# A three-layer field-interaction kernel: x2 summed by GpSimd, six pieces per tile on VectorE, the 0/1 matrix loaded with the fields

### What is the reference?

```python
# inputs (512, 39, 16); f0 (39*39, 128); f1, f2 (128*39, 128)
x0 = xk = inputs
for W in [f0, f1, f2]:
    b, f, d = x0.shape
    g = xk.shape[1]
    z = jnp.einsum('bfd,bgd->bfgd', x0, xk).reshape(b, f * g, d)
    xk = jnp.einsum('bpd,pm->bmd', z, W)
    outs.append(xk)
return jnp.sum(jnp.concatenate(outs, axis=1), axis=-1)      # (512, 384)
```

### What was edited?

GpSimd now also adds `acc` and writes `x2` itself, in all tiles but the last, so `fold` and `finish_x2` leave VectorE there; the sum stands after piece 6 of the next tile. VectorE takes six pieces in every tile (five before in tiles 0, 2, 4 and 6). The 0/1 matrix arrives as 59 columns ahead of the fields in one tensor, in two transfers instead of one for each, and GpSimd casts it into both row ranges in eight operations. ScalarE makes the first `base` copy before the second half of the heads. The idle passes ahead of the first shift go from 40 to 50, and 16 new ones stand between the first five shifts and layer 1.

```diff
-KINDS = ["svsvsvsvsv", "svsvsvsvvv"] * 3 + ["svsvsvsvsv", "ssvsvsvvvv"]
+KINDS = ["svsvsvsvvv"] * (TILES - 1) + ["ssvsvsvvvv"]
-WARM, WARM_LAST, WARM_COLS = 40, 40, 128
+WARM, WARM_MID, WARM_LAST, WARM_COLS = 50, 16, 40, 128
-SEL_BY_DVE = [-1, 0]
-SEL_BY_POOL = [(1, 4), (4, PT)]
+SEL_PARTS = [(-1, 0), (0, 1), (1, 4), (4, PT)]
+X_PARTS = [(0, SEL + N // 2), (SEL + N // 2, SEL + N)]
-SUM_AT = {(2, 0): 0, (3, 0): 1, (4, 0): 2, (5, 0): 3, (6, 0): 4, (7, 0): 5, (7, 9): 6}
-STORE_AT = {(2, 4): 0, (3, 4): 1, (4, 4): 2, (5, 4): 3, (6, 4): 4, (7, 3): 5, (7, 9): 6}
-FOLD_AT = {(j + 1, 1): [j] for j in range(TILES - 2)}
-FOLD_AT[7, 2] = [6]
-FINISH_AT = {(j + 1, 7): [j] for j in range(TILES - 2)}
-FINISH_AT[7, 4] = [6]
+SUM_AT = {(j + 1, 6): j for j in range(TILES - 1)}
+STORE_AT = {(j + 1, 9): j for j in range(TILES - 1)}
...
         def _(sp):
-            sp.dma_start(xrow[:, :], xrows[:, :]).then_inc(x_loaded, 16)
+            c0, c1 = X_PARTS[0]
+            sp.dma_start(xrow[:, c0:c1], xrows[:, c0:c1]).then_inc(x_loaded[0], 16)
...
             keep_warm(vbank[0], WARM)
             for item in SHIFTED[:AHEAD]:
                 shift(*item)
+            keep_warm(Sbank, WARM_MID)
...
-            act.dma_start(selraw[:, :], selects[:, :]).then_inc(sel_loaded, 16)
+            c0, c1 = X_PARTS[1]
+            act.dma_start(xrow[:, c0:c1], xrows[:, c0:c1]).then_inc(x_loaded[1], 16)
...
             head_x(0)
             head_x(1)
+            copy_base(0)
+            act.wait_ge(x_loaded[1], 16)
             head_x(2)
-            copy_base(0)
             head_x(3)
             copy_base(1)
...
-            def fold(j):
+            def fold_last():
+                j = TILES - 1
                 dve.wait_ge(v_ops, V_OPS[V_AT[j, V_OF[j][-1]] + 1])
...
             dve.memset(xhl[F // 32 * 32:REST_ROW, :].bitcast(F32), 0.0).then_inc(gap_ready, 1)
-            dve.wait_ge(sel_loaded, 16)
-            dve.tensor_copy(sel_out(-1, 0), sel_in(-1, 0)).then_inc(sel_dve_ready, 1)
-            dve.tensor_copy(sel_out(0, 1), sel_in(0, 1)).then_inc(sel_dve_ready, 1)
+            dve.memset(sel[F // 32 * 32:REST_ROW, :, :].bitcast(F32), 0.0).then_inc(gap_ready, 1)
...
-                for tile in FOLD_AT.get((j, i), []):
-                    fold(tile)
-                for tile in FINISH_AT.get((j, i), []):
-                    finish_x2(tile)
...
                 pool.tensor_tensor(p[:, 0:HALF], p[:, 0:HALF], p[:, HALF:2 * HALF], ALU.add).then_inc(adds_done[j], 1)
+                pool.wait_ge(adds_done[j], len(adds) + 1)
+                if j == TILES - 1:
+                    pool.tensor_tensor(q[:, :], p[:, 0:M], p[:, M:2 * M], ALU.add).then_inc(q_ready, 1)
+                    return
+                pool.wait_ge(v_ops, V_OPS[V_AT[j, V_OF[j][-1]] + 1])
+                pool.tensor_tensor(p[:, 0:HALF], p[:, 0:HALF], acc[j % 2][:, :], ALU.add).then_inc(adds_done[j], 1)
                 if j >= 2:
 
-                    pool.wait_ge(x2_ready, j - 1)
-                pool.wait_ge(adds_done[j], len(adds) + 1)
-                pool.tensor_tensor(q[j % 2][:, :], p[:, 0:M], p[:, M:2 * M], ALU.add).then_inc(q_ready, 1)
+                    pool.wait_ge(S_full, j - 1)
+                pool.wait_ge(adds_done[j], len(adds) + 2)
+                pool.tensor_tensor(x2[j % 2][:, :], p[:, 0:M], p[:, M:2 * M], ALU.add).then_inc(x2_ready, 1)
...
-            pool.wait_ge(sel_loaded, 16)
-            for t0, t1 in SEL_BY_POOL:
-                pool.tensor_copy(sel_out(t0, t1), sel_in(t0, t1)).then_inc(sel_pool_ready, 1)
+            pool.wait_ge(gap_ready, 2)
+            pool.wait_ge(x_loaded[0], 16)
+            pool.wait_ge(zeros_ready, 1)
+            for part, (t0, t1) in enumerate(SEL_PARTS):
+                if part:
+                    pool.wait_ge(sel_ready, 2 * part)
+                pool.tensor_copy(sel_out(0, t0, t1), sel_in(t0, t1)).then_inc(sel_ready, 1)
+                pool.wait_ge(sel_ready, 2 * part + 1)
+                pool.tensor_copy(sel_out(REST_ROW, t0, t1), sel_in(t0, t1)).then_inc(sel_ready, 1)
```

More of the change, by code:

```diff
@@ L94, in rows_of, with cin @@
     return F * min(SPT, SHIFTS - SPT * t)
-def cin(nc, xrows, selects, xcols, xdiag, w0, w1, w2, y12t, y3):
+def cin(nc, xrows, xcols, xdiag, w0, w1, w2, y12t, y3):
     with ExitStack() as ctx:
@@ L106, in sem @@
             return ctx.enter_context(nc.semaphore(name))
-        xrow = sb("xrow", [F, N])
+        xrow = sb("xrow", [F, SEL + N])
         xhl = sb("xhl", [ROWS_HL, N], F32R)
-        selraw = sb("selraw", [ROWS_HL, SEL])
         sel = sb("sel", [ROWS_HL, PT + 1, ROWS], F32R)
@@ L127, in cin @@
         first_group = sb("first_group", [P, GF * M])
-        q = [sb(f"q{i}", [P, M]) for i in range(2)]
+        q = sb("q", [P, M])
         x2 = [sb(f"x2{i}", [P, M]) for i in range(2)]
@@ L150, in cin @@
         table_ready = sem("table_ready")
-        x_loaded = sem("x_loaded")
-        sel_loaded = sem("sel_loaded")
+        x_loaded = [sem(f"x_loaded{i}") for i in range(len(X_PARTS))]
         gap_ready = sem("gap_ready")
@@ L155, in cin @@
         rest_ready = sem("rest_ready")
-        sel_dve_ready = sem("sel_dve_ready")
-        sel_pool_ready = sem("sel_pool_ready")
+        sel_ready = sem("sel_ready")
         shift_full = sem("shift_full")
@@ L177, in cin @@
         first_sum_ready = sem("first_sum_ready")
-        sum_ready = sem("sum_ready")
+        fold_ready = sem("fold_ready")
+        last_x2_ready = sem("last_x2_ready")
         adds_done = [sem(f"adds_done{j}") for j in range(TILES)]
@@ L206, in sel_in, with sel_out @@
         def sel_in(t0, t1):
-            pitch = [SEL, ROWS_HL]
+            pitch = [SEL + N, F]
             if t0 < 0:
-                return bass.AP(selraw, 0, [pitch, [0, SPT], [1, F]])
-            return bass.AP(selraw, SPT * t0, [pitch, [SPT, t1 - t0], [1, SPT], [1, F]])
-        def sel_out(t0, t1):
+                return bass.AP(xrow, 0, [pitch, [0, SPT], [1, F]])
+            return bass.AP(xrow, SPT * t0, [pitch, [SPT, t1 - t0], [1, SPT], [1, F]])
+        def sel_out(row, t0, t1):
             if t0 < 0:
-                return sel[:, 0, :].rearrange("p (s f) -> p s f", f=F)
-            return sel[:, t0 + 1:t1 + 1, :].rearrange("p t (s f) -> p t s f", f=F)
+                return sel[row:row + F, 0, :].rearrange("p (s f) -> p s f", f=F)
+            return sel[row:row + F, t0 + 1:t1 + 1, :].rearrange("p t (s f) -> p t s f", f=F)
         block = ctx.enter_context(nc.Block())
@@ L249, in shift @@
                     pe.wait_ge(rest_ready, (k + 1) * HEADS // NB)
[L250 to L253, removed]
+                if k == 0 and t in [a for a, _ in SEL_PARTS]:
+                    pe.wait_ge(sel_ready, 2 * ([a for a, _ in SEL_PARTS].index(t) + 1))
                 if u >= len(shift_banks):
@@ L304, in sum_d @@
             def sum_d(j):
-                pe.wait_ge(x2_ready, j + 1)
+                if j == TILES - 1:
+                    pe.wait_ge(last_x2_ready, 1)
+                else:
+                    pe.wait_ge(x2_ready, j + 1)
                 if j == 0:
@@ L370, in head_x @@
                 at = slice(part * HW, (part + 1) * HW)
-                act.activation(xhl[0:F, at], xrow[:, at], ACT.Copy).then_inc(head_ready, 1)
+                act.activation(xhl[0:F, at], xrow[:, SEL + part * HW:SEL + (part + 1) * HW], ACT.Copy).then_inc(head_ready, 1)
             def copy_base(k):
@@ L392, in wait_until_free @@
                 if j >= 2 and g == len(S_OF[j - 2]) - 1:
-                    act.wait_ge(q_ready, j - 1)
+                    act.wait_ge(x2_ready, j - 1)
                 elif j >= 2 and g < len(S_OF[j - 2]):
@@ L419, in _ @@
             act.wait_ge(gap_ready, 1)
-            act.wait_ge(x_loaded, 16)
+            act.wait_ge(x_loaded[0], 16)
             head_x(0)
             head_x(1)
+            copy_base(0)
+            act.wait_ge(x_loaded[1], 16)
             head_x(2)
-            copy_base(0)
             head_x(3)
@@ L448, in rest_x @@
                 dve.wait_ge(head_ready, part + 1)
-                dve.tensor_tensor(xhl[REST_ROW:ROWS_HL, at], xrow[:, at], xhl[0:F, at].bitcast(F32),
+                dve.tensor_tensor(xhl[REST_ROW:ROWS_HL, at], xrow[:, SEL + part * HW:SEL + (part + 1) * HW], xhl[0:F, at].bitcast(F32),
                                   ALU.subtract).then_inc(rest_ready, 1)
@@ L483, in scale_and_sum @@
                 if i == V_OF[j][0] and j >= 2:
-                    dve.wait_ge(sum_ready, j - 1)
+                    dve.wait_ge(x2_ready, j - 1)
                 if i == V_OF[j][0] and j in A_TILES:
@@ L505, in scale_and_sum @@
                     op.then_inc(v_ops, 1)
-            def fold(j):
+            def fold_last():
+                j = TILES - 1
                 dve.wait_ge(v_ops, V_OPS[V_AT[j, V_OF[j][-1]] + 1])
-                if j >= 2:
-                    dve.wait_ge(S_full, j - 1)
+                dve.wait_ge(S_full, j - 1)
```

(44 more changed lines are left out.)

### What did one profiled run look like?

The page is one execution under the profiler, slowest core; times in us unless marked ns, Lnnn a source line. Parts: engine busy times, 40 slices in busy tenths (PEclk is TensorE's granted clock), DMA queues, the critical chain, the costliest instruction groups (busy, mean ns, idle before and its releaser), DMA issues.

```text
span 102.9 us, 1728 instructions; the slowest of 8 cores (100.6 to 102.9 us)
## 1 busy us (share of the span) xinstructions
PE 90.7 (88%) x538; PEld 67.1 (65%) x538; DVE 73.2 (71%) x215; ACT 54.2 (53%) x175; POOL 61.8 (60%) x65
## 2 busy tenths in 40 slices
PE   6913999999999999799899899899899985998970
PEld 6901545455488888588688688678678854867760
DVE  3095725667448889999968998968991867699402
ACT  5403692050088888449849449849442693761210
POOL 1094199995006899818878927886934188486000
PEclk9997559999999999999999999999999999999999
DMA  2899999999700000000000000000000000000000
GB/s 62 217 225 265 322 334 336 306 330 320 269 0 6 3 3 0 0 0 13 0 0 0 6 0 0 3 0 3 0 0 6 0 0 10 0 0 0 0 19 6
DMA packets 3573, 7.89 MB, mean 77 GB/s; under 512 B 773, under 2 KB 1221, under 8 KB 3436
## 3 DMA queue, kind: packets, MB, share of 16 engines
q1 hardware_dynamic: 3460, 7.76, 25.0%
q10 hardware_dynamic: 104, 0.02, 0.1%
HBM read 7.68 MB, written 0.10 MB: 76 GB/s over the span
## 4 chain that ended last, share of the span: by engine, by line
PE 61%; DVE 25%; DMA 4%; issue 4%; ACT 4%; DVEq 0%; ACTq 0%
DVE acc L504 10%; PE l1bank L270 8%; DVE x L518 7%; PE Sbank L270 6%; PE vbank L300 6%; PE vbank L302 5%; PE vbank L301 5%; PE l1bank L335 5%; PE sbank L296 4%; PE sbank L298 4%; PE sbank L297 4%; DMA selraw<-selects 4%; PE Sbank L315 4%; DVE xhl L449 3%; PE sbank L261 2%
## 5 line engine op out<-in xcount | busy, mean ns | idle before, releaser
L411 ACT ACTIVATE prod<-sbank,xcol 128x128 f32<-128x128 f32 x144 | 41.1, 368 | 20.2 <-PE sbank L298 17.3
L574 POOL TENSOR_TENSOR prod<-prod,prod 128x512 f32<-128x512 f32 x28 | 36.1, 1288 | 22.7 <-ACT prod L411 19.9
L504 DVE SCALAR_TENSOR_TENSOR acc<-vbank,xcol,acc 128x128 f32<-128x128 f32 x152 | 42.4, 341 | 4.9 <-PE vbank L302 4.7
L300 PE MATMUL vbank<-w1h,x1l 128*128 128x512 f32 (+1 forms) x37 | 15.4, 417 | 0.5 <-DVE acc L504 0.5
L302 PE MATMUL vbank<-w1l,x1h 128*128 128x512 f32 (+1 forms) x37 | 14.1, 380 | 0.0
L301 PE MATMUL vbank<-w1h,x1h 128*128 128x512 f32 (+1 forms) x37 | 14.0, 379 | 0.0
L564 POOL TENSOR_TENSOR w1l<-w1raw,w1h 128x512 fp32r<-128x512 f32 (+1 forms) x10 | 12.2, 1248 | 3.0 <-ACT w1h L367 2.9
L296 PE MATMUL sbank<-w1h,x1h 128*128 128x512 f32 x33 | 13.4, 406 | 0.0
L298 PE MATMUL sbank<-w1h,x1l 128*128 128x512 f32 x33 | 12.9, 392 | 0.0
L297 PE MATMUL sbank<-w1l,x1h 128*128 128x512 f32 x33 | 12.8, 389 | 0.0
L497 DVE TENSOR_SCALAR acc<-vbank,xcol 128x128 f32<-128x128 f32 x16 | 4.8, 343 | 6.6 <-PE vbank L302 5.0
(11 more groups left out here) (61 smaller groups left out, 111.5 us busy)
## 6 DMA issues: line engine op xcount, KB each, us to landing
w1raw<-w SPq DMA_DIRECT2D x9, 256.0 KB, 8.4
w2raw<-w SPq DMA_DIRECT2D x4, 512.0 KB, 14.0
xd<-xdiag SPq DMA_DIRECT2D x1, 1280.0 KB, 11.8
w0pair<-w SPq DMA_DIRECT2D x3, 256.0 KB, 5.0
w2raw<-w SPq DMA_DIRECT2D x1, 448.0 KB, 15.8
w1raw<-w SPq DMA_DIRECT2D x1, 192.0 KB, 8.9
xrow<-xrows SPq DMA_DIRECT2D x1, 156.0 KB
xcol<-xcols SPq DMA_DIRECT2D x1, 156.0 KB, 8.7
```

The costliest lines, as they stand in the source:

```text
L300: pe.matmul(out, l, wh, start=True, stop=False)
L411: op = act.activation(out[:, e * M:(e + 1) * M], sbank[k % RING][:, e * M:(e + 1) * M], ACT.Copy, scale=xcol[:, j * F + f + e:j * F + f + ...
L504: op = dve.scalar_tensor_tensor(a, src, x, a, ALU.mult, ALU.add)
L574: pool.tensor_tensor(p[:, :], o[:, :], p[:, :], ALU.add).then_inc(adds_done[j], 1)
```

### How long did it take before?

| what | value |
|---|---|
| time, median of 2 runs | 105.43 us (105.18 to 105.68) |
| the profiled execution | 104.71 us; span 102.9 us on the slowest core, 100.6 to 102.9 on the 8 |
| busy on the slowest core | PE 90.7, DVE 73.2, POOL 61.8, ACT 54.2 us |
| chain that ended last | PE 61%, DVE 25%, DMA 4%, ACT 4% |
| scores of layer 2 on PE | from 28.35 to 93.6 us |
| GpSimd addition, mean of one | 128x512 1287 ns, 128x256 731 ns, 128x128 460 ns |

### What happened to the run time?

New time over old: 0.9397, so faster.

The changed kernel takes 98.91 us (median of 11 runs, 98.29 to 99.09) where the kernel before takes 105.14 us (10 runs, 104.54 to 105.82): 6.2 us less. The ratio is 0.9397, 95% interval 0.9367 to 0.9427. The profiled execution took 99.0 us; its cores' spans are 95.9 to 97.2 us. In some executions the cores of one half of the chip show a lower TensorE clock than the others or take over 1% longer; the ratios and their intervals leave these executions out, the medians and ranges do not.

A forecast was written before the change was run, and what follows sets the result against it. TensorE was taken to set the pace in the stage of scores, about 7.4 us a tile. From 105.4 us, 3.8 us of stalls and 1.9 us in the opening were taken off: 99.7 us, range 97.6 to 102.0.

The forecast's parts named there:

- TensorE's waits at the sums, 3.8 us, would go: Stage of scores: TensorE's stalls waiting for x2, 2.8 + 1.0 us, should vanish, saving 3.8 us.
- every engine would stay below TensorE's 7.4 us a tile: Stage of scores: VectorE needs 6.4 us a tile and GpSimd 5.8, both below TensorE's 7.4.
- VectorE's load mattered: Stage of scores: VectorE loses about 9 us of addition and fold, gains 4.5 us from a sixth piece in four tiles.
- layer 1 would start warm, worth 1.9 us: Opening: layer 1 starts at full clock; with the shifts between, up to 2.9 us saved, 1.9 counted.
- this gap as a risk: Opening: the gap between shifts may cool the clock again, so 1.9 us was counted of up to 2.9.
- The slower outcome: Seven tiles: x2 comes 1.5 us after its slot, 10.5 us of stalls, opening gains nothing: 112 us; chance of slower 0.03.

### Why was the prediction right in its sum and wrong in one step?

**The main cause.** The gain of 6.2 us (105.14 to 98.91 us) lies mostly in this: x2 is no longer late where TensorE asks for it. Before, the sum against the fields stood in TensorE's queue just ahead of the moment at which VectorE finished x2 (reached at 58.37, x2 ready at 58.68 us in one tile), and TensorE waited there six times, 3.8 us in all. The change does not ask later. It asks earlier, 4.8 instead of 8.7 us after the tile's end, but GpSimd writes x2 right behind the tile, 3.4 us after its end instead of 9.0. That lateness was the cost, and not how much VectorE had to do, is shown by the kernel before with only the six positions of the sums moved two pieces later: VectorE did all it did before, and the kernel took 100.85 us against 105.20. With the whole tile stage of the change and the old opening it took 100.16 us. So an end to the lateness alone gives 4.35 us. Up to 0.7 us more are left for the rest of the tile stage, and the intervals of those two kernels (ratios 0.9555 to 0.9683 and 0.9456 to 0.9571) just overlap.

**That TensorE's waits at the sums, 3.8 us, would go, and that this is all the tiles can give: right in the mechanism, sized too small.** With the old opening and the tile stage of the change alone the kernel gained 5.0 us (100.16 against 105.20). The part that the forecast left out is the cost of the sum itself after a wait: 0.81 us in the chain before, 0.54 us when x2 is already there, because then its weights are loaded while the matmul ahead still runs (the load starts at 67.87 us, the matmul at 68.10; before, both started at 50.87, when x2 was ready). That is 6 x 0.27 = 1.6 us. A wait of 0.5 us for VectorE at a bank of the scores, near the end, went too, and a new one of 0.7 us came, at the last sum. 3.8 + 1.6 + 0.5 - 0.7 = 5.2 us, and the time from the end of layer 1 to the last sum fell by 5.1 us.

**That every engine would stay below TensorE's 7.4 us a tile: right, but for the end.** The sums follow each other at 7.26 us. In the last two tiles GpSimd is late after all: it waits 2.0 us for VectorE's `acc`, and from 83.5 to 90.4 us its additions and VectorE's last one are the chain, up to the 0.7 us wait at the last sum. The forecast had x2 ready 3.3 us after the tile's end and asked for at 4.8 us, 1.5 us of room; the trace has it ready 3.4 us after the tile's end (66.70 against 63.29) and used at 68.10 us, so 1.4 us.

**That VectorE's load mattered: not borne out.** The forecast set the taken-off additions against the sixth piece as if that balance counted. With five pieces again in four tiles the kernel took 99.06 us against 98.91, and with both additions kept on VectorE, but late sums, 100.85. The sixth piece makes x2 ready 1.0 us sooner, and that is not needed.

**That layer 1 would start warm, worth 1.9 us: wrong.** This is the step that failed. Warm means at the full clock, 2.4 GHz; half clock is 1.2 GHz. The shift did move from 8.4 to 6.5 us, and layer 1 still could not start before about 11, as forecast; but the granted clock averaged 0.50 to 0.64 from 10 to 13 us on all eight cores, so most of that stretch ran at half clock: on the slowest core the first pair of passes of layer 1 took 1.77 us instead of 0.86, and the 16 idle passes that were to warm it took 1.72 us on the path themselves. They stand behind the wait that cools the clock, not in it: TensorE waits 2.2 us ahead of the fourth shift, for the remainders of the second half of the fields. With the 16 passes left out the kernel took 98.14 us; with 40 passes in that wait instead, the clock stayed at full speed on all cores and the kernel took 96.91 us. So 2.0 us more could be had: some 0.8 us by dropping the 16 passes, and 1.2 us by holding the clock. The forecast named this gap as a risk and priced it too low.

The mechanism failed more clearly than the number. With the new opening alone and the old tiles the kernel took 103.96 us against 105.20, 1.2 us less; over the three executions on which the ratio rests it is 1.6 us, with an interval of 1.1 to 2.0 us that just reaches the 1.9 us. No run splits what the opening did give; the traces show an earlier first shift, fewer passes at half clock, and some cores on which the clock held. Of the changed kernel, 11 of the 12 executions with a clock for each core had one to four cores at 0.994 or more, with spans of 93.4 to 94.2 us; but the slowest core, which sets the time, was at 0.982 or less in every one, with a span of 96.5 to 97.3 us. By the Trainium skill, TensorE: Matmul & The Clock Gate, section "What's actually happening", throttled is the default state and activity releases it; the run with 40 passes in the wait agrees, with 1.00 against 0.50 to 0.64 from 10 to 13 us.

**Why the end came out near all the same.** 3.8 + 1.9 = 5.7 us were forecast, 5.0 + 1.2 = 6.2 us were measured: the tiles gave 1.2 us more, the opening 0.7 us less (0.3 us by the other count), and the two errors partly cancel. That is luck. Another 0.3 us of the distance from 99.7 to 98.91 us lies in the start: the forecast counted from 105.4, and over ten executions the kernel before takes 105.14 us.

**The slower outcome, GpSimd too late with x2,** did not come about. Even with a fourth addition on GpSimd in four of the tiles, the kernel took 99.06 us, and x2 was there 0.3 us before TensorE used it.

### What carries over to other kernels?

When an engine in order waits for a result, first move the place in its queue where it asks for it: here one line brought 4.35 us, and how busy the engines that produce it were hardly mattered. A wait ahead of a matmul can cost more than its length, since its weights are not loaded ahead (here 0.27 us each time). Idle passes that are to hold the clock belong into the wait that cools it; behind it they run at half clock on the path (here 16 passes took 1.72 us there, while 40 at full clock fitted into a wait of 2.2 us).

### What did the runs show of the hardware?

VectorE's addition with both inputs in SBUF stretches while GpSimd adds. Two stretches of the kernel before (start us, us, engine, line) show both ends of it:

```profile
65.11 2.71 POOL L574 TENSOR_TENSOR prod<-prod,prod 128x512 f32<-128x512 f32 x2
65.42 1.13 DVE L518 TENSOR_TENSOR x<-x,q 128x128 f32<-128x128 f32 x1
...
94.11 0.45 POOL L586 TENSOR_TENSOR q<-prod 128x128 f32<-128x128 f32 x1
...
96.12 0.29 DVE L518 TENSOR_TENSOR x<-x,q 128x128 f32<-128x128 f32 x1
```

With GpSimd in its additions the same operation takes 1.13 us, with GpSimd idle 0.29 us. The accumulations that read one input from PSUM take 341 ns before and 344 ns in the changed kernel, with more GpSimd work beside them. The remainders of the fields show it as well: in the changed kernel one takes 0.95 us while GpSimd adds the halves of the weights. But beside GpSimd's casts, which read SBUF too, they take 0.42 us, as long as with GpSimd idle in the kernel before. The Trainium skill, SBUF — State Buffer, section "Who interferes with whom", says that a VectorE instruction with two SBUF inputs contends with a GpSimd instruction that reads SBUF, and that one with at most one does not; these traces agree for GpSimd's additions and show no such stretch beside its casts. No run here took the contention away by itself, so what it cost before stays open; with it still there and the sums placed later, the kernel was 0.7 us slower by the medians (100.85 against 100.16 us) than with x2 on GpSimd.

The clock differs from core to core of one run. In the kernel with the new opening and the old tiles, layer 1 ended between 24.5 and 27.1 us on the eight cores, by whether the clock had fallen; with 40 passes in the wait, between 24.1 and 25.3. The time is that of the slowest core, so a clock that falls on some cores costs about as much as one that falls on all: the changed kernel took 98.56 us with four cores at 0.982 and 99.0 us with eight.

A granted clock of 1.00 in a trace is not proof by itself. In the kernel before it reads 1.00 from 7 to 16 us on cores 0, 3, 5 and 6, yet by the timeline the first pair of passes of layer 1 took 1.91 us there, as on cores where it reads 0.50, and not the 1.02 us of the later pairs. The length of the passes has to say the same, as it does with 40 passes in the wait.
